# Layer norms, a sum of squares, a g3 row and the lambda factor on ScalarE, and keys and values in lane order

**Profiler page.** One profiled execution on the slowest core, in us unless ns is written; L12 is line 12 of the kernel. 1 busy time (PEld: TensorE's weight loads), 2 busy tenths in 40 slices (PEclk: granted clock), 3 DMA queues, 4 the chain that ended last, 5 costly groups with the idle time before them and its releaser, 6 DMA issues.

```text
span 5569.0 us, 59857 instructions
## 1 busy us (share of the span) xinstructions
PE 4516.0 (81%) x16642; PEld 2763.9 (50%) x16642; DVE 5080.9 (91%) x8345; ACT 2811.2 (50%) x4923; POOL 2894.2 (52%) x2852
## 2 busy tenths in 40 slices
PE   2467788888888888888887888888888888888898
PEld 1334454554555445555554555455455545555555
DVE  7999999999999999999999999999999999998552
ACT  1245455555545555455555545555554555545453
POOL 2345555564655646555555555556465564655331
PEclk7678899999999999999999999999999999999999
DMA  1000000000000000000000000000000000000000
GB/s 72 4 4 4 4 8 8 5 8 5 8 9 8 8 5 4 9 8 9 5 9 4 8 9 8 8 5 8 5 8 9 8 8 5 4 8 4 4 4 12
DMA packets 35609, 46.90 MB, mean 8 GB/s; under 512 B 1440, under 2 KB 34336, under 8 KB 34848
## 3 DMA queue, kind: packets, MB, share of 16 engines
q1 hardware_dynamic: 34368, 39.09, 2.1%
q10 hardware_dynamic: 864, 3.35, 0.2%
HBM read 25.66 MB, written 16.78 MB: 8 GB/s over the span
## 4 chain that ended last, share of the span: by engine, by line
DVE 46%; PE 30%; issue 15%; ACT 5%; POOL 4%; DVEq 0%; DMA 0%; ACTq 0%; POOLq 0%; SPq 0%
DVE prod L700 6%; PE pf L892 6%; PE pz L959 6%; DVE m_st L801 5%; PE ph L959 5%; DVE kv L683 5%; PE tu L993 5%; DVE wv L708 4%; DVE prod L675 3%; DVE gh L780 3%; PE tu L983 3%; DVE gh L795 2%; DVE ga L786 2%; PE pf L1011 2%; ACT mn L546 2%
## 5 line engine op out<-in xcount | busy, mean ns | idle before, releaser
L435 POOL TENSOR_TENSOR m_rs<-m_mv,consts 128x4 f32<-128x4 f32 x256 | 267.1, 1043 | 1476.4 <-DVE m_mv L807 1476.4
L428 POOL TENSOR_TENSOR gh<-gh,hs 128x512 f32<-128x512 f32 x384 | 546.7, 1424 | 500.2 <-DVE gh L795 500.2
L959 PE MATMUL pz<-hs,wgru 128*128 128x512 f32 x1536 | 747.2, 610 | 0.0
L959 PE MATMUL ph<-hs,wgru 128*128 128x512 f32 x1536 | 722.6, 593 | 0.0
L546 ACT ACTIVATE mn<-tu,m_rs 128x256 f32<-128x256 f32 x1024 | 494.6, 565 | 447.5 <-POOL m_rs L440 446.8
L531 ACT ACTIVATE ga<-pz,bz_half 128x512 f32<-128x512 f32 x512 | 350.7, 685 | 656.0 <-PE pz L959 656.0
L795 DVE TENSOR_TENSOR_SCAN gh<-ga,gh 128x512 f32<-128x512 f32 x512 | 625.2, 1221 | 8.8
L675 DVE TENSOR_TENSOR prod<-ve,ke 128x2048 f32<-128x2048 f32 x256 | 609.3, 2380 | 3.4
L700 DVE TENSOR_TENSOR prod<-qe,kv 128x2048 f32<-128x2048 f32 x256 | 584.2, 2282 | 0.1
L708 DVE TENSOR_REDUCE wv<-prod 128x128 f32<-128x2048 f32 x256 | 582.9, 2277 | 0.8
L683 DVE TENSOR_REDUCE kv<-prod 128x128 f32<-128x2048 f32 x256 | 582.7, 2276 | 0.9
(11 more groups left out here) (111 smaller groups left out, 8931.2 us busy)
## 6 DMA issues: line engine op xcount, KB each, us to landing
xa<-in_x SPq DMA_DIRECT2D x32, 512.0 KB, 3.9
out_x<-xf SPq DMA_DIRECT2D x32, 512.0 KB, 2.9
wgru<-in_wgru SPq DMA_DIRECT2D x1, 4096.0 KB, 23.3
ff<-in_ff ACTq DMA_DIRECT2D x2, 1024.0 KB, 10.2
w12f<-in_w12f ACTq DMA_DIRECT2D x1, 768.0 KB, 6.4
wqkv<-in_wqkv SPq DMA_DIRECT2D x1, 768.0 KB, 13.6
wfuse<-in_wfuse SPq DMA_DIRECT2D x1, 512.0 KB, 21.4
rows<-in_rows ACTq DMA_DIRECT2D x1, 392.0 KB, 3.0
```

The source lines that it names most:

```text
L428: nc.gpsimd.tensor_tensor(gh[:, u % 2, c], gh[:, u % 2, c], hs[:, u % CHAINS, c], ALU.add)\
L959: last = nc.tensor.matmul(zh[z][:, :], wgru[:, w, z, i, c * P:(c + 1) * P], src[:, i], start=i == 0, stop=i == C - 1)
```

**Starting point.**

| what | value |
|---|---|
| time, median of 3 (5572.87 to 5574.56) | 5573.52 us |
| the profiled execution's span | 5569.0 us |
| VectorE busy, whole span | 5080.9 us (91%) |
| TensorE busy | 4516.0 us (81%) |
| ScalarE busy | 2811.2 us (50%) |
| GpSimd busy | 2894.2 us (52%) |
| 3000 to 4000 us: PE, VectorE, ScalarE, GpSimd busy | 838.13, 955.73, 531.83, 556.71 us |
| VectorE n2, L755, x128 (one of the six groups) | 110.9 us |
| VectorE n3, L770, x128 | 74.8 us |
| VectorE xn, L647, x128 | 55.3 us |
| VectorE row sum of squares, L732, x128 | 50.7 us |
| VectorE fn, L834, x128 | 43.9 us |
| VectorE kv by lambda, L691, x128 | 32.5 us |
| VectorE elu of q, L655, and of k, L656, x128 each | 52.3, 73.7 us |

**Reference program.**

```python
# x: (32, 512, 256); H = 16 heads of HD = 16; _layernorm has no gain
def attn(x, ...):                       # x is the layer norm of the input
    xn = rms(x, g1)
    Q, K, V = (einsum(xn, W).reshape(b, s, H, HD) for W in (Wq, Wk, Wv))
    Q1, Q2 = split(elu(Q)); K1, K2 = split(elu(K))          # halves of the lane axis e
    kv1 = einsum('bshe,bshd->bsed', K1, V) * SCALE          # per position, over heads
    kv2 = einsum('bshe,bshd->bsed', K2, V) * SCALE
    w = einsum('bshe,bsed->bshd', Q1, kv1) - lmb * einsum('bshe,bsed->bshd', Q2, kv2)
    a = (0.8 * rms(w, g2)).reshape(b, s, E)
    a = rms(a, g3) + a
    return gelu(a @ W1.T) @ W2.T + a
x = x + attn(layernorm(x))
x = x + ternary_ffn(layernorm(x))
x = x + bidirectional_mingru(layernorm(x))   # 4 layers: gates, clip, scan, layer norm; then fusion
x = x + gelu(layernorm(x) @ w1 + b1) @ w2 + b2
```

**Change tried.** Six groups of work go from VectorE to ScalarE: the four layer norms' scaling (xn, n2, n3, fn) as x * r + (-mean * r), with two more small GpSimd instructions each for the bias; the sum of squares, as the accumulated output of the Square; the factor of lambda. The g3 row is made on ScalarE as g3 * r + 1, so that at2 = at * row is one VectorE instruction. The columns of Wk and Wv are put in lane order on the host, so that elu is one instruction for q and k. The place of each piece in the schedule stays.

```diff
+            def affine_one(rs, mv, add, neg, step, root, done, s, i):
+                nc.gpsimd.tensor_tensor(rs[:, 1:2], mv[:, 0:1], consts[:, MINUS, 0:1], ALU.mult).then_inc(neg.sem, 1)
+                inv_sqrt(rs[:, 0:1], mv[:, 1:2], 1, add, step, root, s, i)
+                pool.wait_ge(neg.sem, neg.at(s, i))
+                pool.wait_ge(root.sem, root.at(s, i))
+                nc.gpsimd.tensor_tensor(rs[:, 1:2], rs[:, 1:2], rs[:, 0:1], ALU.mult).then_inc(done.sem, 1)
...
             def a_x2(s, j):
                 pool.wait_ge(A["mv2"].sem, A["mv2"].at(s, j))
-                inv_sqrt(b_rs[:, 0:1], b_mv[:, 0, 1:2], 1, LN_ADD, A["rs2a"], A["rs2"], s, j)
+                pool.wait_ge(A["n2"].sem, A["n2"].at(s, j - 1))
+                affine_one(b_rs[:, 0], b_mv[:, 0], LN_ADD, A["neg2"], A["rs2a"], A["rs2b"], A["rs2"], s, j)
...
         def _(act):
+            def a_xn(s, j):
+                act.wait_ge(A["rs1"].sem, A["rs1"].at(s, j // NT))
+                act.wait_ge(A["t1"].sem, A["t1"].at(s, j - 1))
+                for i in range(NT):
+                    nc.scalar.activation(xn[:, i], xa[:, j + i], ACT.Identity, scale=a_rs[:, 0, i:i + 1],
+                                         bias=a_rs[:, 1, i:i + 1]).then_inc(A["xn"].sem, 1)
+            def a_kv(s, j):
+                act.wait_ge(A["kvr"].sem, A["kvr"].at(s, 2 * j + 1))
+                second = kv[:, :].rearrange("p (d e) -> p d e", d=HD)[:, :, HALF:]
+                nc.scalar.activation(second, second, ACT.Copy, scale=neg_lam[:, 0:1]).then_inc(A["kv"].sem, 1)
...
-                nc.scalar.activation(ve[:, :].rearrange("p (d h) -> p h d", d=HD),
-                                     product["qkv"].rearrange("p (h d) -> p h d", d=HD), ACT.Copy)\
-                    .then_inc(A["v"].sem, 1)
+                nc.scalar.activation(ve[:, :], product["qkv"], ACT.Copy).then_inc(A["v"].sem, 1)
...
-                nc.scalar.activation(sq[:, 1], at[:, :], ACT.Square).then_inc(A["sq3"].sem, 1)
+                nc.scalar.activation(sq[:, 1], at[:, :], ACT.Square, accum_out=r3[:, 0:1])\
+                    .then_inc(A["ms3"].sem, 1)
+            def a_rmsc(s, j):
+                act.wait_ge(A["r3"].sem, A["r3"].at(s, j))
+                act.wait_ge(A["at2"].sem, A["at2"].at(s, j - 1))
+                nc.scalar.activation(g3f[:, :], g3_row, ACT.Copy, scale=r3[:, 1:2], bias=1.0)\
+                    .then_inc(A["gf"].sem, 1)
+            def a_n2(s, j):
+                act.wait_ge(A["rs2"].sem, A["rs2"].at(s, j))
+                act.wait_ge(A["t3"].sem, A["t3"].at(s, j - 1))
+                nc.scalar.activation(n2[:, :], x2[:, j % 2], ACT.Identity, scale=b_rs[:, 0, 0:1],
+                                     bias=b_rs[:, 0, 1:2]).then_inc(A["n2"].sem, 1)
...
         def _(dve):
-                nc.vector.scalar_tensor_tensor(qe[:, :], em[:, 0:D], 1.0, a0[:, 0:D], ALU.subtract, ALU.max)
-                nc.vector.scalar_tensor_tensor(ke[:, :].rearrange("p (e h) -> p h e", e=HD),
-                                               em[:, D:].rearrange("p (h e) -> p h e", e=HD), 1.0,
-                                               a0[:, D:].rearrange("p (h e) -> p h e", e=HD),
-                                               ALU.subtract, ALU.max).then_inc(A["elu"].sem, 1)
+                nc.vector.scalar_tensor_tensor(qk[:, :], em[:, :], 1.0, a0[:, :], ALU.subtract, ALU.max)\
+                    .then_inc(A["elu"].sem, 1)
...
-            def a_rmsb(s, j):
-                dve.wait_ge(A["sq3"].sem, A["sq3"].at(s, j))
-                nc.vector.tensor_reduce(r3[:, 0:1], sq[:, 1], AX_X, ALU.add).then_inc(A["ms3"].sem, 1)
             def a_rmsc(s, j):
-                dve.wait_ge(A["r3"].sem, A["r3"].at(s, j))
+                dve.wait_ge(A["gf"].sem, A["gf"].at(s, j))
                 dve.wait_ge(A["t2"].sem, A["t2"].at(s, j - 1))
                 dve.wait_ge(A["xa"].sem, A["xa"].at(s, j - 1))
-                nc.vector.scalar_tensor_tensor(at2[:, :], g3_row, r3[:, 1:2], at[:, :], ALU.mult, ALU.mult)\
-                    .then_inc(A["u"].sem, 1)
-                dve.wait_ge(A["u"].sem, A["u"].at(s, j))
-                nc.vector.tensor_tensor(at2[:, :], at2[:, :], at[:, :], ALU.add).then_inc(A["at2"].sem, 1)
+                nc.vector.tensor_tensor(at2[:, :], at[:, :], g3f[:, :], ALU.mult).then_inc(A["at2"].sem, 1)
```

More of the change, by code:

```diff
@@ L235, in build @@
         a_mv = sb("a_mv", NT, 2)
-        a_rs = sb("a_rs", NT)
+        a_rs = sb("a_rs", 2, NT)
         xnT = sb("xnT", C, P)
         em = sb("em", 2 * D)
-        qe = sb("qe", D)
-        ke = sb("ke", D)
+        qk = sb("qk", 2 * D)
         ve = sb("ve", D)
@@ L250, in build @@
         at2 = sb("at2", D)
+        g3f = sb("g3f", D)
         attT = sb("attT", C, P)
@@ L255, in build @@
         b_mv = sb("b_mv", 2, 2)
-        b_rs = sb("b_rs", 2)
+        b_rs = sb("b_rs", 2, 2)
         n2 = sb("n2", D)
@@ L277, in build @@
         f_mv = sb("f_mv", NT, 2)
-        f_rs = sb("f_rs", NT)
+        f_rs = sb("f_rs", 2, NT)
         fnT = sb("fnT", C, T)
@@ L292, in build @@
         A = {n: event("a_" + n, k, e) for n, k, e in (
-            ("bn1", NJ, nc.vector), ("mv1", NJ, nc.vector), ("rs1a", PAIR, nc.gpsimd), ("rs1", PAIR, nc.gpsimd),
-            ("xn", NJ, nc.vector), ("t1", NJ, nc.tensor), ("e1", NJ, nc.scalar), ("qkv", NJ, nc.tensor),
+            ("bn1", NJ, nc.vector), ("mv1", NJ, nc.vector), ("neg1", PAIR, nc.gpsimd),
+            ("rs1a", PAIR, nc.gpsimd), ("rs1b", PAIR, nc.gpsimd), ("rs1", PAIR, nc.gpsimd),
+            ("xn", NJ, nc.scalar), ("t1", NJ, nc.tensor), ("e1", NJ, nc.scalar), ("qkv", NJ, nc.tensor),
@@ L295, in build @@
             ("relu", NJ, nc.scalar), ("v", NJ, nc.scalar), ("exp", NJ, nc.scalar), ("elu", NJ, nc.vector),
-            ("kvp", 2 * NJ, nc.vector), ("kvr", 2 * NJ, nc.vector), ("kv", NJ, nc.vector), ("wp", 2 * NJ, nc.vector),
+            ("kvp", 2 * NJ, nc.vector), ("kvr", 2 * NJ, nc.vector), ("kv", NJ, nc.scalar), ("wp", 2 * NJ, nc.vector),
             ("w", 2 * NJ, nc.vector), ("sq", NJ, nc.scalar), ("ms", NJ, nc.vector), ("r2a", NJ, nc.gpsimd),
-            ("r2", NJ, nc.gpsimd), ("at1", NJ, nc.vector), ("at", NJ, nc.vector), ("sq3", NJ, nc.scalar),
@@ L299, in build @@
-            ("ms3", NJ, nc.vector), ("r3a", NJ, nc.gpsimd), ("r3", NJ, nc.gpsimd), ("u", NJ, nc.vector),
+            ("r2", NJ, nc.gpsimd), ("at1", NJ, nc.vector), ("at", NJ, nc.vector), ("ms3", NJ, nc.scalar), ("r3a", NJ, nc.gpsimd), ("r3", NJ, nc.gpsimd), ("gf", NJ, nc.scalar),
             ("at2", NJ, nc.vector), ("xa", NJ, nc.gpsimd), ("t2", NJ, nc.tensor), ("e2", NJ, nc.scalar),
             ("w1", NJ, nc.tensor), ("gelu", NJ, nc.scalar), ("w2", NJ, nc.tensor), ("x2", NJ, nc.vector),
-            ("bn2", NJ, nc.vector), ("mv2", NJ, nc.vector), ("rs2a", NJ, nc.gpsimd), ("rs2", NJ, nc.gpsimd),
@@ L303, in build @@
-            ("n2", NJ, nc.vector), ("t3", NJ, nc.tensor), ("e3", NJ, nc.scalar), ("ffn", NJ, nc.tensor),
-            ("x3", NJ, nc.vector), ("bn3", NJ, nc.vector), ("mv3", NJ, nc.vector), ("rs3a", NJ, nc.gpsimd),
-            ("rs3", NJ, nc.gpsimd), ("n3", NJ, nc.vector), ("t4", NJ, nc.tensor),
+            ("bn2", NJ, nc.vector), ("mv2", NJ, nc.vector), ("neg2", NJ, nc.gpsimd), ("rs2a", NJ, nc.gpsimd), ("rs2b", NJ, nc.gpsimd),
+            ("rs2", NJ, nc.gpsimd), ("n2", NJ, nc.scalar), ("t3", NJ, nc.tensor), ("e3", NJ, nc.scalar), ("ffn", NJ, nc.tensor),
@@ L306, in build @@
+            ("x3", NJ, nc.vector), ("bn3", NJ, nc.vector), ("mv3", NJ, nc.vector), ("neg3", NJ, nc.gpsimd), ("rs3a", NJ, nc.gpsimd),
+            ("rs3b", NJ, nc.gpsimd), ("rs3", NJ, nc.gpsimd), ("n3", NJ, nc.scalar), ("t4", NJ, nc.tensor),
             ("e4", NJ, nc.scalar))}
@@ L315, in build @@
         Fv = {n: event("f_" + n, k, e) for n, k, e in (
-            ("bn", NJ, nc.vector), ("mv", NJ, nc.vector), ("rsa", PAIR, nc.gpsimd), ("rs", PAIR, nc.gpsimd),
-            ("n", NJ, nc.vector), ("xb", PAIR, nc.gpsimd), ("t", PAIR * C, nc.tensor), ("e", PAIR * C, nc.scalar),
+            ("bn", NJ, nc.vector), ("mv", NJ, nc.vector), ("neg", PAIR, nc.gpsimd),
+            ("rsa", PAIR, nc.gpsimd), ("rsb", PAIR, nc.gpsimd), ("rs", PAIR, nc.gpsimd), ("n", NJ, nc.scalar), ("xb", PAIR, nc.gpsimd), ("t", PAIR * C, nc.tensor), ("e", PAIR * C, nc.scalar),
             ("g", PAIR * G, nc.tensor), ("hid", PAIR * G, nc.scalar), ("o", NJ, nc.tensor), ("out", NJ, nc.vector))}
@@ L387, in inv_sqrt, with affine_tiles @@
                 nc.gpsimd.tensor_tensor(out_ap, out_ap, neg_half[:, 0:n], ALU.pow).then_inc(done.sem, 1)
+            def affine_tiles(rs, mv, add, neg, step, root, done, s, i):
+                nc.gpsimd.tensor_tensor(rs[:, 1], mv[:, :, 0], consts[:, MINUS, 0:NT], ALU.mult).then_inc(neg.sem, 1)
+                inv_sqrt(rs[:, 0], mv[:, :, 1], NT, add, step, root, s, i)
+                pool.wait_ge(neg.sem, neg.at(s, i))
+                pool.wait_ge(root.sem, root.at(s, i))
```

(70 more changed lines are left out.)

**After the run.** New time over old: 1.0627, so slower.

The changed kernel takes 5922.91 us (median of 4 runs, 5922.16 to 5924.4), the kernel before 5573.53 us beside it: ratio 1.0627, 95% interval 1.0612 to 1.0642. It is 349 us slower.

What follows compares the result with a forecast made beforehand. The prediction took VectorE to bound the kernel: 430 us gained from work removed, some 376 us given back in waits for the g3 row, so 5520 us likeliest, range 5330 to 5660; chances faster 0.62, same 0.08, slower 0.30.

Steps and rivals of the forecast that it cites:

- VectorE bounds the kernel: From 3000 to 4000 us VectorE was put at 955.8 us busy, PE at 838.1, mostly waiting for VectorE.
- The row comes behind the gates' tanh and the gelu: At VectorE's at2 product: a new wait of 4 us, from 2802.77 against the gelu's end at 2806.44, held by PE.
- the credit: Of the 416 us of new waits at at2, some 40 us were to replace waits VectorE already had.
- 526 us of rows: Work leaving VectorE: six groups 368 us, one at2 instruction less a product 120, two elu instructions made one some 38.
- the stretched durations: n2 subtraction (866 ns) and at2 addition (804 ns), twice their kind's 0.4 us beside GpSimd additions; if stretch moves, 430 us left.
- off the path: GpSimd's two more small instructions per norm and ScalarE's new work were taken not to lengthen the run.
- The steepest case named: Strongest way to slower: at2's wait is 6.5 us in 64 tiles and 2 in the others, 544 us; time about 5690.
- The mechanism named: VectorE's at2 product waits for the g3 row, which ScalarE makes behind its half's tanh and gelu: 416 us.
- both of its terms: The gain from work taken off VectorE, 430 us, and the loss from waiting for the g3 row, some 376 us.

**Why the prediction was wrong.**

The forecast was 5520 us, some 1% faster; the kernel took 5922.91 us, 6% slower. The main cause of the measured outcome is the place of the g3 row in ScalarE's program order. ScalarE makes this row (g3 times the tile's factor, plus 1), and VectorE's at2 product, attention's result times the row, has to wait for it. Moving that one instruction ahead of the tanh and the gelu of its half, with the same instructions on every engine, took the kernel from 5922.91 to 5415.65 us, and VectorE's wait for the row from 583 to 60 us. The row alone, put into the kernel before, cost 443 us (5573.81 to 6016.64 us), and the change without it ran in 5439.82 us.

1. *VectorE bounds the kernel.* Right for the kernel before: it was busy 955.7 of 1000 us, so a wait of its own lengthens the run. The 583 us of wait cost 483 us by the kernel with at2 back on VectorE, where two instructions do the work of one, and 507 us by the kernel with the row first. It holds less once the work is gone: with the row first VectorE was busy 88% of the span, where it was busy 91% before.

2. *The row comes behind the gates' tanh and the gelu, while TensorE has about 13 us of work from elu and VectorE about 7.* Right. In a half of the changed kernel 13.6 us lie between the end of elu and the row, VectorE filled 6.7 of them and stood 6.88. The Trainium skill, page "PSUM — Partial Sum Buffer", section "Engine vs sequencer instructions", says that the queues of ScalarE, VectorE and GpSimd are strictly first in, first out; by that, a row whose input is ready still waits for what stands ahead of it. The trace agrees: the factor was ready at 2888.26 us, and the row started at 2897.74, behind a gelu that waited 2.24 us for TensorE.

3. *The wait is 5 us in the 64 tiles whose half has a gelu and 1.5 in the other 64, 416 us; 40 of it replace waits of today, so 376 are given back.* This step failed: the wait was taken too low in both kinds of tile, and the credit was eaten up. Directly behind a gelu VectorE stood 7.4 us a tile (417 us in 56 tiles), where the prediction's own 13 less 7 gives 6 and it put down 5. In the other 72 tiles it stood 2.3 us a tile (166 us), where it put down 1.5. Two waits of today did shrink, before the gates' multiply and before the last sum of the recurrence, by some 39 us together; but the wait before the statistics rose from 46 to 173 us and the one before elu from 7 to 35, so that VectorE's idle time outside the wait for the row went from 488 to 624 us and nothing was won. The wait was 583 us, and moving the row out of it gave 507.

4. *526 us of rows go, 430 us of them are gained.* This step failed, and by more. With the row first, all parts of the change together gained 158 us (5573.81 to 5415.65), and without the row 134. The 272 us between 430 and 158 lie in three places, by the traces of the kernel before and of the kernel with the row first.
   - Some 24 us are rows mis-sized: the durations of VectorE's rows add up to 5448 us before and to 5043 with the row first, which is 406 less. The at2 product alone is 30 us above the forecast: it took 661 ns there, where 430 were put down.
   - 74 us were never busy time: VectorE's busy time fell by 332 us only (5080.9 to 4748.4). Its row durations before add up to 367 us more than its busy time, so that much of them lay over a neighbour; with the row first it is 294.
   - 173 us came back as idle time of VectorE (488 to 661): 60 of them before the row, 57 more before the statistics, which wait for TensorE's turn, 28 more before elu, and smaller ones. TensorE in turn waits longer for ScalarE's attT copy, 122 us before and 213 after; n2 and n3 now stand ahead of that copy on ScalarE. That this order, and not another part of the change, keeps the 173 us is argued from the traces; no run took it apart.

5. *Part of the stretched durations moves to neighbours, 96 us.* About right: with the row first the groups that stayed on VectorE grew by some 94 us on balance, the products with ve from 609.3 to 626.5 us, those with kv from 584.2 to 609.3, the gates' multiply from 397.9 to 444.7, the clip from 216.1 to 243.2. What made each of them grow was not taken apart. The at2 instruction took 804 ns on average before, 809 with at2 alone put back on VectorE, and 429 in the changed kernel, where it is one product and the wait had moved it past GpSimd's addition. The Trainium skill, page "SBUF — State Buffer", section "Who interferes with whom", says that a VectorE instruction with two SBUF inputs contends with a GpSimd instruction that reads SBUF, and that the contention is an exclusive lock. The trace agrees: in the kernel with the row first the at2 product, begun at 2760.74 beside a GpSimd addition, took 0.71 us where it takes 0.43 alone, and ended 0.28 us after that addition; in the kernel before the at2 addition, begun at 2803.26 beside another, took 1.38 us and ended 0.29 us after it.

6. *The lambda factor, the layer norms and GpSimd's added instructions are off the path.* For the lambda factor this is shown: put back on VectorE alone, the kernel took 5951.51 us, 29 us more, about what VectorE's own work grew by (27 us), though ScalarE no longer stood 752 us for it. For the norms and GpSimd's added instructions no run shows it; the 173 us of point 4 speak against it in part.

In all: forecast 430 gained less 376 lost; measured 158 gained less 507 lost. The steepest case named, 5690 us, kept the gain of 430 and so still fell 230 us short. The mechanism named was the one that ruled; both of its terms were sized for the kinder side, and together they made a gain of what was a loss.

**What to carry to other kernels.**

When work moves from a full engine to one that is half idle, ask what stands ahead of it there in program order and when that can run. 50% busy says nothing of it: the moved 0.5 us instruction was ready 9.5 us before its turn. If the loaded engine then reads the result in the same stage, most tiles pay (105 of 128 here). Putting the moved piece at the front of its stage took away most of the wait here (583 to 60 us); a stage earlier was not tried.

Row durations of an engine that overlaps its instructions add up to more than its busy time; compare the two before a sum of removed rows is called a gain. Here the rows fell by 406 us, the busy time by 332 and the run by 158.

**What the runs showed of the hardware.**

- TensorE's granted clock, mean over 1000 to 5000 us: 0.95 before, 0.91 changed, 0.96 with at2 back on VectorE. It was lower where TensorE stood more for VectorE's x2 (421, 779 and 377 us over the run, in that order), and the feed-forward's 128x512 product took 683 ns on average in the changed kernel, 629 before. One place in the kernel before shows it close up: TensorE stood 5.40 us for x2, the granted clock from 2815 to 2819 us was then 0.57, between the two levels of 1.2 and 2.4 GHz, and four of these products took 3.27 us; from 2803 to 2806 us, at 1.00, four took 1.88.
- ScalarE's scaling of a 128x256 tile with a column for scale and one for bias took 589 ns (n2, n3); its Square of the same size took 411. The row sum adds an instruction of 196 ns to each of the 128 Squares that give one, 25.1 us in all.
- ScalarE's copy of v took 604 ns before, when its output was strided, and 378 in lane order, with the same 128x256 elements.
